# Gated delta-rule layer on eight cores: decay projections one step per slot instead of four in every fourth slot

**Trace summary.** The page is one execution under the profiler, slowest core; times in us unless marked ns, Lnnn a source line. Parts: engine busy times, 40 slices in busy tenths (PEclk is TensorE's granted clock), DMA queues, the critical chain, the costliest instruction groups (busy, mean ns, idle before and its releaser), DMA issues. The chain is left out here.

```text
span 569.0 us, 26901 instructions; the slowest of 8 cores (558.8 to 569.0 us)
## 1 busy us (share of the span) xinstructions
PE 504.6 (89%) x11542; PEld 419.3 (74%) x11542; DVE 390.8 (69%) x1026; ACT 288.7 (51%) x703; POOL 235.0 (41%) x320
## 2 busy tenths in 40 slices
PE   6876989899988999698989897979998989898995
PEld 6765777787776877687877776868787768787883
DVE  1885759878866889487877798867786845423344
ACT  3723446864635476555555577645564553342110
POOL 3043353454544553354545435635563663310000
PEclk9958879979998999899999999999998987999999
DMA  5994011121212111212021111111100000000000
GB/s 154 279 307 123 4 31 57 30 69 31 68 32 77 32 59 30 65 34 68 32 77 32 60 30 56 34 60 31 59 13 22 3 24 2 3 1 2 0 1 18
DMA packets 23686, 30.03 MB, mean 53 GB/s; under 512 B 4688, under 2 KB 16144, under 8 KB 23568
## 3 DMA queue, kind: packets, MB, share of 16 engines
q1 hardware_dynamic: 23568, 28.31, 16.5%
HBM read 28.04 MB, written 0.26 MB: 50 GB/s over the span
## 5 line engine op out<-in xcount | busy, mean ns | idle before, releaser
L1364 POOL TENSOR_TENSOR ksuf<-ksuf,totals 128x256 f32<-128x256 f32 x96 | 67.5, 704 | 193.5 <-PE bank L440 193.5
L1078 DVE SCALAR_TENSOR_TENSOR conv<-bank,conv_all,conv 128x253 f32<-128x253 f32 (+2 forms) x288 | 124.6, 474 | 7.9 <-issue 0.4
L386 PE MATMUL bank<-hT,w_qkv 128*128 128x256 f32 x384 | 101.0, 409 | 2.8 <-issue 2.4
L1125 DVE TENSOR_TENSOR kq<-kq,totals 128x512 f32<-128x512 f32 x96 | 74.2, 773 | 15.9 <-PE bank L440 15.9
L386 PEld LDWEIGHTS bank<-hT,w_qkv 128*128 128x128 f32 x384 | 72.5, 198 | 14.2 <-issue 3.1
L440 PE MATMUL bank<-kq,ksuf 128*32 128x32 f32 (+2 forms) x2944 | 69.6, 209 | 6.3 <-issue 5.8
L440 PEld LDWEIGHTS bank<-kq,ksuf 128*32 128x32 f32 (+1 forms) x2944 | 53.8, 118 | 24.7 <-issue 21.2
L806 ACT ACTIVATE conv<-bank,conv_all 128x256 f32<-128x256 f32 x96 | 40.1, 471 | 38.4 <-PE bank L386 38.0
L851 ACT ACTIVATE X_low<-bank 128x64 f32<-128x64 f32 x64 | 14.4, 225 | 63.8 <-PE bank L497 63.8
L497 PE MATMUL bank<-X_low,IP_low 32*32 32x16 f32 x2048 | 31.2, 182 | 17.4 <-issue 11.8
L1144 DVE COPY_PREDICATED low<-masks_low,bank 128x128 f32<-128x128 int32 x80 | 27.9, 349 | 21.5 <-PE bank L440 21.5
(11 more groups left out here) (158 smaller groups left out, 1024.7 us busy)
## 6 DMA issues: line engine op xcount, KB each, us to landing
w_qkv<-in_w_qkv SPq DMA_DIRECT2D x48, 256.0 KB, 3.8
w_o<-in_wo SPq DMA_DIRECT2D x16, 256.0 KB, 2.8
w<-in_w SPq DMA_DIRECT2D x3, 1024.0 KB, 12.6
g_b<-in_g_b SPq DMA_DIRECT2D x16, 128.0 KB, 2.1
f_b<-in_f_b SPq DMA_DIRECT2D x13, 128.0 KB, 3.9
gate_T<-in_gate SPq DMA_DIRECT2D x1, 704.0 KB, 15.9
up_T<-in_up SPq DMA_DIRECT2D x1, 704.0 KB, 10.5
down_T<-in_down SPq DMA_DIRECT2D x1, 640.0 KB, 10.4
```

The lines of the kernel that those rows point to most:

```text
L386: mm = pe.matmul(projected(i, s)[:, e * S:(e + 1) * S], w_qkv[:, s % 2, i, k, e * HD:(e + 1) * HD], hT[:, k, :], start=(k == 0), stop=(k = ...
L1078: op = dve.scalar_tensor_tensor(out=acc, in0=projected(i, s)[:, e * S:(e + 1) * S - back], scalar=conv_all[:, i, head, TAPS - 1 - back:TAP ...
L1125: dve.tensor_tensor(view, view, tot.unsqueeze(1).unsqueeze(3).to_broadcast([P, 2, r, m]), ALU.mult).then_inc(kq_up, 1)
L1364: pool.tensor_tensor(view, view, right.unsqueeze(2).to_broadcast([P, right.shape[1], m]), ALU.mult).then_inc(ks_up, 1)
```

**Starting point.**

| | before |
|---|---|
| median of 3 runs | 582.28 us |
| lowest, highest | 578.76, 586.54 us |
| span of the profiled execution, slowest core | 569.0 us |
| spans of the eight cores | 558.8 to 569.0 us |
| TensorE busy | 504.6 us (89%) |
| VectorE busy | 390.8 us (69%) |
| ScalarE busy | 288.7 us (51%) |
| GpSimd busy | 235.0 us (41%) |
| granted TensorE clock, mean of that core | 0.944 |

**Reference program.**

```python
h = rmsnorm(x, norm1_w)
q, k, v = (silu(conv4(h @ w, conv)) for w, conv in ((wq, conv_q), (wk, conv_k), (wv, conv_v)))
g = -exp(A_log)[:, None] * softplus(h @ f_a @ f_b + dt_bias)   # decay, per head and channel
beta = sigmoid(h @ b_w)
for t in range(S):                                             # per head
    St = St * exp(g[t])[..., None]
    St = St + beta[t] * k[t][..., None] * (v[t] - k[t] @ St)
    o[t] = q[t] @ St
og = rmsnorm(o * sigmoid(h @ g_a @ g_b)) * onorm_w
x1 = x + og @ wo
x1 = x1 + (silu(h2 @ w1) * (h2 @ w3)) @ w2                     # h2 = rmsnorm(x1, norm2_w)
x2 = layernorm(x + x1)
out = layernorm(x2 + ternary_ffn(x2))
```

**Modification.** Steps 0 to 3 (ahead of the slots) and steps 4 to 7 (all in slot 2) stay as they are. Steps 8 to 15 are now projected and bias-added one per slot, step t+5 in slot t, for t from 3 to 10. All of them go to bank `PJ[1]`, after q or k taps of the slot have read it, and the gate product of the next slot, in the same bank, waits for their bias addition. The waits of the q, k, v projections for a group's additions are gone but for step 4. The loads of `f_b` come one per slot, on two semaphores. Exponentials, logarithms, maxima and table changes stay in slots 2, 6 and 10.

```diff
     def decay_bank(s):
-        return bank[2 + s] if s < GROUP else PJ[(s + 1) % 2]
+        return bank[2 + s] if s < GROUP else PJ[(s + 1) % 2] if s < 2 * GROUP else PJ[1]
...
# SyncE, in the loop over slots
-                g, k = (t + 1) // GROUP + 1, (t + 1) % GROUP
-                if 1 < g < STEPS // GROUP and k < GROUP - 1:
-                    sp.wait_ge(g_mm, GROUP * g)
-                    load_fb(g, k)
-                    if k == GROUP - 2:
-                        load_fb(g, GROUP - 1)
+                if 2 * GROUP <= t + GROUP + 2 < STEPS:
+                    sp.wait_ge(g_mm, t + 3)
+                    load_fb(t + GROUP + 2)
...
# TensorE, decay_projection(s)
-                if g > 0:
+                if s >= 2 * GROUP:
+                    pe.wait_ge(fb_in[s % 2], 16 * ((s - GROUP) // 2 + 1))
+                    pe.wait_ge(conv_ready[1], s - 3)
+                elif g > 0:
...
# TensorE, project(i, s)
                 elif i == 0:
-                    if s % GROUP == 0 and s > 0:
+                    if s == GROUP:
                         pe.wait_ge(g_x, s + GROUP)
                     need(pe, conv_ready[2], s)
                 elif i == 1:
-                    if s % GROUP == 0 and s > 0:
-                        pe.wait_ge(g_x, s + GROUP - 1)
                     need(pe, gate_ready, s - 1)
...
# TensorE, gate(s)
-                if s % GROUP == GROUP - 2:
-                    need(pe, g_x, capped(GROUP * (s // GROUP + 2) - 1))
+                if s > 1:
+                    pe.wait_ge(g_x, capped(s + GROUP + 2))
...
# TensorE, slot: d = t + GROUP + 1
                 if middle:
                     pairs_level(0, m)
-                if ahead:
-                    decay_projection(a)
+                if t == 2:
+                    decay_projection(GROUP)
+                if t > 2 and d < STEPS:
+                    decay_projection(d)
                 if back:
                     inverse_xt(5, b)
-                if ahead:
-                    decay_projection(a + 1)
-                    decay_projection(a + 2)
-                    decay_projection(a + 3)
+                if t == 2:
+                    for i in range(1, GROUP):
+                        decay_projection(GROUP + i)
...
# VectorE, slot
-                if ahead:
-                    decay_x(a)
+                if t == 2:
+                    decay_x(GROUP)
                 if back:
                     level_kq(6, b)
                 if middle:
                     copy_low(0, m)
-                if ahead:
-                    decay_x(a + 1)
-                    decay_x(a + 2)
+                if t == 2:
+                    decay_x(GROUP + 1)
+                    decay_x(GROUP + 2)
                 if middle:
                     level_kq(0, m)
+                if t == 2:
+                    decay_x(GROUP + 3)
+                if t > 2 and d < STEPS:
+                    decay_x(d)
                 if ahead:
-                    decay_x(a + 3)
                     decay_exp1(a // GROUP, 0)
```

More of the change, by code:

```diff
@@ L208, in attention @@
     gb_in, wo_in = ([sem(f"{x}_in{i}") for i in range(2)] for x in ("gb", "wo"))
-    fb_in, ffn_in = sem("fb_in"), sem("ffn_in")
+    fb_in, ffn_in = [sem(f"fb_in{i}") for i in range(2)], sem("ffn_in")
     g_mm, g_exp, g_x = sem("g_mm"), sem("g_exp"), sem("g_x")
@@ L271, in _, with load_fb @@
         def _(sp):
-            def load_fb(g, k):
-                sp.dma_start(f_b[:, k * 2 * HD:(k + 1) * 2 * HD], ins["f_b"][:, bass.ts(g * GROUP + k, 2 * HD)]
-                             ).then_inc(fb_in, 16)
+            def load_fb(s):
+                k = s % GROUP
+                sp.dma_start(f_b[:, k * 2 * HD:(k + 1) * 2 * HD], ins["f_b"][:, bass.ts(s, 2 * HD)]
+                             ).then_inc(fb_in[s % 2], 16)
             def load_qkv(i, s):
@@ L322, in _ @@
             for k in range(GROUP):
-                load_fb(1, k)
+                load_fb(GROUP + k)
             for s in range(3, STEPS + 2):
@@ L352, in decay_projection @@
                 g, k = divmod(s, GROUP)
-                if k == 0:
-                    pe.wait_ge(fb_in if g else first_fb_in, 16 * GROUP * g if g else 16)
+                if s == 0:
+                    pe.wait_ge(first_fb_in, 16)
                 if s == 1:
                     pe.wait_ge(next_fb_in, 16)
-                if g > 0:
+                if s == GROUP:
+                    for i in range(2):
+                        pe.wait_ge(fb_in[i], 16 * GROUP // 2)
+                if s >= 2 * GROUP:
+                    pe.wait_ge(fb_in[s % 2], 16 * ((s - GROUP) // 2 + 1))
+                    pe.wait_ge(conv_ready[1], s - 3)
+                elif g > 0:
                     if k < 2:
@@ L599, in slot @@
             def slot(t, front, middle, back, outp, last, ahead):
-                f, m, b, o, l = t + 1, t, t - 1, t - 2, t - 3
-                a = (t // GROUP + 1) * GROUP
+                f, m, b, o, l, d = t + 1, t, t - 1, t - 2, t - 3, t + GROUP + 1
                 drain = t >= STEPS
```

**After the run.** Change in run time: +1.7%.

The changed kernel takes 591.91 us (median of 4 runs, 588.5 to 598.09) beside 581.83 us of the kernel before. The ratio is 1.0172, with a 95% interval of 1.0089 to 1.0255: slower by 1.7%. A second measurement on another chip gave 589.87 us beside 576.59 us, ratio 1.0252 (1.0192 to 1.0312). So the kernel is slower beyond the noise; whether by more or less than 2% the two measurements leave open. In some executions, whatever the kernel, the cores of one half of the chip ran at a lower clock and took longer: such executions are left out of all ratios and of the times of the experiments, but one of them, 598.09 us, is in the median above (the others took 588.5, 589.61 and 594.22 us), and the first profile of the changed kernel is of it.

The account below looks back on a forecast made before the run. TensorE was taken to set the pace in the touched slots. Added 19.6 us less 10 us from the bursts gave +9.6 us, taken as 9 us: 591 us, range 581 to 599 us.

Parts of the forecast that it names:

- TensorE sets the pace in plain slots: Slots the change touches: TensorE runs nearly without a gap; one without decay work takes 26.5 us between gate products.
- The new wait: Before the next slot's gate product, for the bias addition reading the same bank: 1.4 us in each of eight slots.
- 1.08 us of TensorE work added to each slot: One decay projection in each of eight slots; with the wait, eight times 2.45 us are 19.6 us added.
- small gaps would absorb a little: TensorE's small gaps later in a slot may absorb some of the +9.6 us, so 9 us was taken.
- The bursts give back 5 us each, 10 us in all: Slots 6 and 7: of 9.2 us removed per burst, about 4.2 us kept, so 10 us go over two bursts.
- The way to the other side, 578 us: ScalarE's burst ends earlier, waits of slots 6 and 7 go (18.4 us saved), new wait halves (14 us added).

**Why the prediction was right, and where its terms were off.**

The prediction was 591 us, 9 us more than before; measured were 591.91 us and, on a second chip, 589.87 us. The main cause of the slowdown is a new wait of TensorE: the gate product of each slot now waits for the bias addition that reads its bank, while VectorE is behind, and leaves TensorE idle before eight gate products, 10.9 us together where the kernel before had next to none, against a rise of 10.1 us in the measured time. Between the gate products of slots 3 and 11 an average core became 13.1 us longer; TensorE's busy time in it stayed at 212 us, and its idle time grew by 13.2 us.

1. **TensorE sets the pace in plain slots.** Right. A wait of 1.4 to 2.0 us put before the gate product of six slots of the kernel before, with its bursts and all its work unchanged, made 10.1 us of idle time and took the kernel from 580.4 us to 592.3 and 592.9 us. Nothing later in the slot gave it back; TensorE's busy time even grew by 3.8 us, at a clock of 0.964 in place of 0.976.

2. **The new wait, forecast as 1.4 us in each of eight slots.** Right in size: 1.38 us in five of them, 1.74 us in one, 1.13 us in the two slots that follow the exponentials. The gate product starts 0.10 us after the addition's end in all eight. On the chip where the changed kernel averaged 590.9 us, moving the addition ahead of three other VectorE operations cut the idle time from 11.2 us to 2.6 us and the time to 586.3 us. With the gate product moved behind the k projection in both kernels, neither waits for the addition, and the two differ by 2.4 us over the eight slots in place of 12.0 us (shortest of eight cores in each slot).

3. **1.08 us of TensorE work added to each slot.** Together with the wait the prediction had 2.45 us per slot. In the five plain slots it came to 148.0 - 134.6 = 13.4 us, 2.7 us per slot (shortest of eight cores in each slot). The guess that small gaps would absorb a little, for which 9 us was taken in place of 9.6 us, failed: TensorE's idle time away from the gates did not shrink but grew, by 2.5 us over the eight slots.

4. **The bursts give back 5 us each, 10 us in all.** This term was too large, and near the truth by luck. In the three slots with exponentials or their tail the kernel became 1.4 us shorter, where 3 x 2.45 - 10 = -2.6 us had been implied; so the bursts gave back about 8.8 us. Of these, 8 x 1.08 = 8.6 us are the projections themselves, which only moved; of the waits in the bursts hardly anything went. TensorE still waits 1.58 us for `X_low` behind ScalarE's and VectorE's burst, as it did before (1.57 us). The term was half of the 9.2 us by which slots 6 and 7 exceeded two plain ones on one core. That core's slot 7 was long, as the first line here shows beside core 0's slot 7 (kernel before; slot's stretch and length, the clock third from the end):

```profile
217.76:249.56 31.80, 26.43 (x696) 22.11 (x695) 23.39 (x60) 22.04 (x51) 13.05 (x17) 0.95 0.15 45
216.07:244.55 28.48, 25.02 (x696) 20.88 (x694) 23.12 (x60) 21.98 (x51) 13.04 (x17) 1.00 0.19 50
```

   By the shortest of eight cores the excess of slots 6 and 7 over two plain ones is 29.9 + 28.0 - 2 x 26.2 = 5.5 us, of which 4.3 us are projections. On the mean of the eight cores it is 7.2 us. So a pair of burst slots held 1.2 to 2.9 us of waits, not the 4.9 us that were read from the one core.

5. **The way to the other side, 578 us.** It needed all the waits of slots 6 and 7 to go and VectorE to catch up by half. Neither happened: the 1.58 us wait stands, and VectorE is as late at the gate as before. In the trace of the kernel before, its level 0 product ends at 277.67 us, 0.5 us after TensorE would have reached the gate with one more projection ahead of it (276.06 + 1.08 = 277.14 us). In slot 9 of the changed kernel it ends at 313.20 us, again 0.5 us after TensorE is there (314.08 - 1.38 = 312.70 us), since the v taps ahead of it end only at 312.0 us.

By the shortest slots the terms were +19.6 - 10 = +9.6 us forecast and +12.0 us measured; the two measurements of the whole kernel were +10.1 us and +13.3 us. The first median hangs in part on one execution of 598.09 us; without it the means are 590.8 and 582.2 us, 8.5 us apart. So the point forecast met the first measurement more closely than its terms deserve: the bursts gave back 1.2 us less and the plain slots cost 1.1 us more than assumed.

The wait before the gate is not the whole slowdown. With the addition moved earlier the idle time before the gates fell by 8.3 us on an average core, but TensorE's idle time elsewhere in the eight slots rose by 3.4 us, the eight slots became 5.2 us shorter and the measured time 4.6 us. Its busy time did not change. So other waits took back the rest, among them a new one of 0.67 us for a copy of ScalarE in slot 7. Compared with the kernel before, 5.9 us of idle time away from the gates remain in that kernel, and it is 1.6% slower. Which order of the engines' work causes these other waits stays open, and a bank of its own for the decay projections, which should take the gate product out of this wait altogether, was not tried.

The repeated gap is a case of what the Trainium skill, Perfetto Trace Analysis, section "Optimization Strategy", calls consistent bubbles: the same gap, again and again, on the engine that should be saturated, can mean that there are too few buffers in PSUM. This trace agrees as far as it goes: the gap of 1.38 us stands where a PSUM bank waits for its reader; no run here adds a bank.

**What to carry to other kernels.**

Splitting a burst into one part per slot keeps the sum of the work and adds one hand-over per slot. Before counting on a gain, look at who uses the shared bank next, and at how far behind its reader is at that moment; here the reader was 1.4 us behind, and eight hand-overs cost more than two bursts gave back. Take out of such a gain first what is only moved: of the 8.8 us that the bursts gave back, 8.6 us were the projections' own time. An instruction that waits for nothing on the engine that sets the pace may be filler under another engine's latency: moving the gate product away opened a wait of 0.47 us in every slot of both kernels and made the kernel before some 6 us slower (584.1 and 589.0 us beside 580.4 us).

**What was not expected of the hardware.**

A longer wait can cost more than its own length, through the clock. With the bias addition moved 2.3 us later, the waits were 3.7 to 4.9 us, and after seven of the eight on one core the gate product took 2.05 us in place of 1.10 us. In one of these slots the next projection took 3.62 us in place of 1.99 us, with a granted clock of 0.50 (1.2 GHz) in the rows from 314.7 to 321 us and 1.00 (2.4 GHz) from 322 us on. After the eighth the gate product still took 1.10 us, but the clock was 0.50 in the row from 210 to 211 us, and the projection took 3.37 us. The low clock cost 1.4 to 3.0 us per slot, 16.9 us on that core. That kernel took 628.5 us, where the changed kernel and the 21.6 us of longer waits would give 591.9 + 21.6 = 613.5 us. The Trainium skill, TensorE: Matmul & The Clock Gate, section "What's actually happening", says that the array's clock has just these two states, the lower one being that of an engine that was idle; these rows agree.

Shorter waits are not safe either. Counted is whether the clock was 0.50 anywhere between the gate product and the turning of k, 3.47 us later, over eight cores and eight slots. In the changed kernel, on both chips, it was so in 7 of 128 cases, all behind the wait of 1.74 us in slot 5. In the kernel before with a wait of 1.1 to 2.0 us put ahead of six gate products it was so in 18 of 48 cases, and with the later addition in all 64. In the kernel before, without such waits, it was so in none of 64, though its clock, too, was below full elsewhere in these slots (mean 0.976).

A wait for another engine's semaphore may be listed under "issue". All the waits for the bias addition were; the engine to blame was found only by laying the end of VectorE's instruction beside the start of TensorE's, 0.10 us apart in every slot.
